# Routing tables of a mixture of experts in half precision with another layout, constant products during the first gather, and expert splits spread over seven tiles

## The diff under test

Three things change. The table operands that hold tile, slot, row number and probability remainder become float16, the constant counting grids are written out in full by GpSimd, and every table has the row group as its innermost dimension instead of the tile or slot; TensorE reads columns of those tables with a step. TensorE runs 36 products of constants, whose result nothing reads, after the row-number product. The low split of expert 3 moves behind tile 0 and the probability tables ahead of `low_x(0)`; the other low splits are distributed by piece over tiles 1 to 6 (`LOW_AFTER`, run behind the tile of that number), and ScalarE's high split of expert 6 moves from tile 3 to tile 4.

```diff
--- before.py
+++ after.py
@@ -45,8 +45,10 @@
 HALF = WE // 2
 READY = 3
 PEELED = 3
-HIGH_BEFORE = {2: 5, 3: 6, 5: 7}
-LOW_BEFORE = {1: 4, 3: 5, 4: 6, 6: 7}
+HIGH_BEFORE = {2: 5, 4: 6, 5: 7}
+LOW_AFTER = {0: ((3, 0), (3, 1)), 1: ((4, 0),), 2: ((4, 1), (5, 0)), 3: ((5, 1),), 4: ((6, 0), (6, 1)), 5: ((7, 0),),
+             6: ((7, 1),)}
+WARM = 36
 GAP_STEP = 6 * TOPK
 
 EPS_LN = 1e-5
@@ -143,9 +145,14 @@
         def pair(i):
             return h_flat[:, i * TOPK * NTOK:(i + 1) * TOPK * NTOK].rearrange("p (k i) -> p k i", k=TOPK)
 
-        top, pick, prob, pos, tile_of, slot_of, tile_x = (pair(i) for i in range(7))
+        top, pick, prob, pos, tile_x = (pair(i) for i in range(5))
         gap, ex, den = pair(7)[:, 0, :], pair(7)[:, 1, :], pair(8)[:, 0, :]
-        row_no, prob_lo = pair(9), pair(10)
+
+        def pair16(i):
+            return pair(5 + i // 2).rearrange("p k i -> p (k i)").bitcast(F16).rearrange(
+                "p (a k i) -> p a k i", a=2, k=TOPK)[:, i % 2, :, :]
+
+        tile_of, slot_of, row_no, prob_lo = (pair16(i) for i in range(4))
         at = 11 * TOPK * NTOK
         tab = h_flat[:, at:at + 3 * NT].rearrange("p (v t) -> p v t", v=3)
         te_f = h_flat[:, at + 3 * NT:at + 4 * NT]
@@ -164,12 +171,17 @@
         add_id = y_tmp[:, 0, 2 * NT:3 * NT].bitcast(U32)
         slot_w = y_tmp[:, 0, 0:NT]
         zeros = x_in[:, 0, :]
-        in_slot = x_in[:, :, :].rearrange("p t d -> p (t d)").bitcast(F16)[:, 0:TOPK * NTOK * P].rearrange("p (j m) -> p j m", m=P)
+        in_slot = x_in[:, :, :].rearrange("p t d -> p (t d)").bitcast(F16)[:, 0:TOPK * NTOK * P].rearrange(
+            "p (k m i) -> p k m i", k=TOPK, m=P)
         row_entry = xn[:, :, :].rearrange("p t d -> p (t d)").bitcast(F16)[:, 0:TOPK * NTOK * NT].rearrange(
-            "p (j t) -> p j t", t=NT)
-        prob_entry = second_space[:, :].bitcast(F16)[:, 0:TOPK * NTOK * 2 * NT].rearrange("p (j v t) -> p j v t", v=2, t=NT)
+            "p (t j) -> p t j", t=NT)
+        prob_entry = second_space[:, :].bitcast(F16)[:, 0:TOPK * NTOK * 2 * NT].rearrange("p (v t j) -> p v t j", v=2, t=NT)
         in_tile = wqT[:, :, :].rearrange("p t d -> p (t d)").bitcast(F16)[:, 0:TOPK * NTOK * NT].rearrange(
-            "p (j t) -> p j t", t=NT)
+            "p (t j) -> p t j", t=NT)
+
+        slot_grid = xqT[:, :, :].rearrange("p k m -> p (k m)").bitcast(F16)[:, 0:P * NTOK].rearrange("p (m i) -> p m i", m=P)
+        tile_grid = first_space[:, KD * S // 2:KD * S // 2 + 2 * D].bitcast(F16)[:, 0:NT * TOPK * NTOK].rearrange(
+            "p (t j) -> p t j", t=NT)
 
 
         XG = 3
@@ -205,7 +217,7 @@
             csmax_s csc_s crq_s aq_s cq_s tB tB_v tB_a cqT_s aqT_s cscbc_s mm2 y_s res_s
             r_stats r_aggr r_var_s r_rstd_s xn2_s xn2T_s logits logits_s router score_s x_out_s xn2_out_s gate_t_s
             wl0 wl1 wl0_late wl1_late whi_s wlo_s
-            rt exp_s used_s prefix table idx_s te_s table_free
+            rt exp_s used_s grid_s prefix table idx_s te_s table_free
             h_pad_s ix_s gather0 gather1 gather2 pXt x_hi_s x_lo_s up gate_s_s h_ready pTt h_hi_s h_lo_s down y_ready add0 add1 add2 init_s"""
         s = {k: sem(k) for k in names.split()}
         wl = [s["wl0"], s["wl1"]]
@@ -419,6 +431,10 @@
             second_rstd(B - 1)
 
 
+            g.iota(tile_grid, pattern=[[1, NT], [0, TOPK * NTOK]], base=0, channel_multiplier=0,
+                   allow_small_or_imprecise_dtypes=True).then_inc(s["grid_s"], 1)
+            g.iota(slot_grid, pattern=[[1, P], [0, NTOK]], base=0, channel_multiplier=0,
+                   allow_small_or_imprecise_dtypes=True).then_inc(s["grid_s"], 1)
             g.wait_ge(s["idx_s"], 2)
             g.wait_ge(s["xn2_out_s"], 16 * B)
             g.wait_ge(s["x_out_s"], 16 * B)
@@ -467,8 +483,8 @@
 
         @block.vector
         def _(v):
-            def split_low(e):
-                for n in range(2):
+            def split_low(e, halves=range(2)):
+                for n in halves:
                     v.wait_ge(s["whi_s"], 2 * e + n + 1)
                     v.scalar_tensor_tensor(out=piece(w_lo, e, n), in0=stage_of(e)[n], scalar=WSCALE,
                                            in1=piece(w_hi, e, n), op0=ALU.mult, op1=ALU.subtract).then_inc(s["wlo_s"], 1)
@@ -786,17 +802,16 @@
                                         op0=ALU.mult, op1=ALU.add))
 
             J = TOPK * NTOK
-            tile_b = tile_of[:, :, :].rearrange("p k i -> p (k i)").rearrange("p (j a) -> p j a", a=1).to_broadcast([P, J, NT])
-            iota_tb = iota_t[:, :].rearrange("p (a t) -> p a t", a=1).to_broadcast([P, J, NT])
-            step(v.tensor_tensor(in_tile, iota_tb, tile_b, ALU.is_equal))
-            row_b = row_no.rearrange("p k i -> p (k i)").rearrange("p (j a) -> p j a", a=1).to_broadcast([P, J, NT])
-            v.tensor_tensor(row_entry, in_tile, row_b, ALU.mult)
-            iota_pb = iota_p[:, :].rearrange("p (a m) -> p a m", a=1).to_broadcast([P, NTOK, P])
+            def by_row(ap, n):
+                return ap.rearrange("p k i -> p (k i)").rearrange("p (a j) -> p a j", a=1).to_broadcast([P, n, J])
+
+            v.wait_ge(s["grid_s"], 2)
+            step(v.tensor_tensor(in_tile, tile_grid, by_row(tile_of, NT), ALU.is_equal))
+            v.tensor_tensor(row_entry, in_tile, by_row(row_no, NT), ALU.mult)
             v.wait_ge(s["init_s"], 16)
             for k in range(TOPK):
-                slot_b = slot_of[:, k, :].rearrange("p (j a) -> p j a", a=1).to_broadcast([P, NTOK, P])
-                v.tensor_tensor(in_slot[:, k * NTOK:(k + 1) * NTOK, :], iota_pb, slot_b, ALU.is_equal
-                                ).then_inc(s["table_free"], 1)
+                slot_b = slot_of[:, k, :].rearrange("p (a i) -> p a i", a=1).to_broadcast([P, P, NTOK])
+                v.tensor_tensor(in_slot[:, k, :, :], slot_grid, slot_b, ALU.is_equal).then_inc(s["table_free"], 1)
 
             ends_b = n_ends[:, :].rearrange("p (a e) -> p a e", a=1).to_broadcast([P, NT, E])
             iota_te = iota_t[:, :].rearrange("p (t a) -> p t a", a=1).to_broadcast([P, NT, E])
@@ -834,12 +849,10 @@
                 v.tensor_tensor(h_lo[:, :, :].rearrange("p k m -> p (k m)"), pB[0][:, 0:HP],
                                 h_hi[:, :, :].rearrange("p k m -> p (k m)"), ALU.subtract).then_inc(s["h_lo_s"], 1)
 
+            for n_v, src in enumerate((p_hi[:, :, :], prob_lo)):
+                last = v.tensor_tensor(prob_entry[:, n_v, :, :], in_tile, by_row(src, NT), ALU.mult)
+            last.then_inc(s["table_free"], 1)
             low_x(0)
-            split_low(READY)
-            for n_v, src in enumerate((p_hi[:, :, :], prob_lo)):
-                prob_b = src.rearrange("p k i -> p (k i)").rearrange("p (j a) -> p j a", a=1).to_broadcast([P, J, NT])
-                last = v.tensor_tensor(prob_entry[:, :, n_v, :], in_tile, prob_b, ALU.mult)
-            last.then_inc(s["table_free"], 1)
             tile(0)
             v.wait_ge(s["table"], 2)
             step(v.tensor_copy(tab[:, 1:3, :], pY[1][:, 0:2 * NT].rearrange("p (v t) -> p v t", v=2)))
@@ -847,10 +860,11 @@
             step(v.tensor_tensor(slot_w, tab[:, 1, :], tab[:, 2, :], ALU.add))
             v.wait_ge(s["gate_t_s"], 1)
             v.tensor_scalar(slot_w, slot_w, gates_t[:, 1:2], 1.0 / WSCALE, ALU.mult, ALU.mult).then_inc(s["idx_s"], 1)
-            for t in range(1, E - 1):
-                if t in LOW_BEFORE:
-                    split_low(LOW_BEFORE[t])
-                tile(t)
+            for t in range(E - 1):
+                if t > 0:
+                    tile(t)
+                for e, n in LOW_AFTER[t]:
+                    split_low(e, [n])
             with v.Fori(E - 1, NT - 1) as t:
                 tile(t)
             tile(NT - 1, more=False)
@@ -1256,9 +1270,11 @@
             for j in range(TOPK * NTOK):
                 if j % NTOK == 0:
                     pe.wait_ge(s["table_free"], j // NTOK + 1)
-                last = pe.matmul(pH[1][:, 0:NT], in_slot[:, j, :], row_entry[:, j, :],
+                last = pe.matmul(pH[1][:, 0:NT], in_slot[:, j // NTOK, :, j % NTOK], row_entry[:, :, j],
                                  start=(j == 0), stop=(j == TOPK * NTOK - 1))
             last.then_inc(s["table"], 1)
+            for _ in range(WARM):
+                pe.matmul(pB[1][:, 0:P], ones[:, :], before[:, :], start=True, stop=True)
 
 
             def turn_x(t, j, count):
@@ -1314,7 +1330,8 @@
 
             pe.wait_ge(s["table_free"], TOPK + 1)
             for j in range(TOPK * NTOK):
-                last = pe.matmul(pY[1][:, 0:2 * NT], in_slot[:, j, :], prob_entry[:, j, :, :].rearrange("p v t -> p (v t)"),
+                last = pe.matmul(pY[1][:, 0:2 * NT], in_slot[:, j // NTOK, :, j % NTOK],
+                                 prob_entry[:, :, :, j].rearrange("p v t -> p (v t)"),
                                  start=(j == 0), stop=(j == TOPK * NTOK - 1))
             last.then_inc(s["table"], 1)
```

(1 more changed line is left out.)

## The computation

```python
x = x + tanh(g_xattn) * xattn(layernorm(x), side, ctx)     # int8 products with smoothing
scores = einsum('btd,ed->bte', xn, Wg)                     # xn = layernorm(x)
topk_s, topk_i = top_k(scores, 2)
w = softmax(topk_s) spread over the experts
for e in range(8):
    h = silu(xn @ W1[e].T) * (xn @ W2[e].T)                # 512 -> 352
    y = y + w[..., e:e+1] * (h @ W3[e].T)                  # 352 -> 512
x = x + tanh(g_ffn) * y
```

## The kernel as it stood

| what | value |
|---|---|
| median time | 521.84 us |
| profiled execution, its time | 519.52 us |
| its span | 517.4 us |
| PE busy | 382.3 us (74%) |
| DVE busy | 303.1 us (59%) |
| ACT busy | 186.5 us (36%) |
| POOL busy | 203.5 us (39%) |
| mean granted clock of TensorE | 0.895 |
| expert weights (1088 KB), issue to landing | 6.8 us |

### Profiler output for the unedited kernel

One profiled execution on the slowest core, in us unless ns is written; L12 is line 12 of the kernel. 1 busy time (PEld: TensorE's weight loads), 2 busy tenths in 40 slices (PEclk: granted clock), 3 DMA queues, 4 the chain that ended last, 5 costly groups with the idle time before them and its releaser, 6 DMA issues.

```text
span 517.4 us, 7947 instructions
## 1 busy us (share of the span) xinstructions
PE 382.3 (74%) x2313; PEld 251.4 (49%) x2314; DVE 303.1 (59%) x527; ACT 186.5 (36%) x302; POOL 203.5 (39%) x216
## 2 busy tenths in 40 slices
PE   0336456756664974441789999999999999999981
PEld 0234443644343543230455656666666666666650
DVE  4698999899999779858668542222222322222220
ACT  0334154234314535434155633333333333333320
POOL 2430565184347421401124554544444444444321
PEclk9999759886896887675699999999999999999997
DMA  6916514731541162690766645444444455444333
GB/s 247 427 67 257 201 41 163 243 125 41 185 180 41 46 219 73 260 348 6 243 208 180 139 74 99 82 81 81 84 82 86 80 87 90 84 82 87 69 42 41
DMA packets 19313, 68.15 MB, mean 132 GB/s; under 512 B 2464, under 2 KB 2464, under 8 KB 15200
## 3 DMA queue, kind: packets, MB, share of 16 engines
q0 software_dynamic: 8736, 20.45, 22.0%
q1 hardware_dynamic: 6864, 40.13, 20.8%
q10 hardware_dynamic: 3696, 7.34, 3.7%
HBM read 49.04 MB, written 18.87 MB: 131 GB/s over the span
## 4 chain that ended last, share of the span: by engine, by line
PE 51%; DVE 25%; issue 10%; POOL 6%; DMA 3%; ACT 2%; POOLq 0%; ACTq 0%; DVEq 0%
PE pH L1284 24%; PE pY L1301 13%; DVE w_lo L473 5%; PE pA L1268 3%; POOL w_hi L384 2%; PE pA L1060 2%; POOL w_hi L363 2%; PE pB L1170 2%; PE pB L1292 2%; PE pY L1177 2%; DVE r_st L643 1%; DVE xn L523 1%; DVE xn L499 1%; PE pB L1060 1%; DVE ax L505 1%
## 5 line engine op out<-in xcount | busy, mean ns | idle before, releaser
L1284 PE MATMUL pH<-w_hi,first_space 128*128 x624 | 148.4, 317 | 4.0 <-DVE first_space L823 4.0
L1284 PE MATMUL pH<-w_lo,first_space 128*128 x312 | 98.6, 316 | 0.0
L1284 PEld LDWEIGHTS pH<-w_hi,first_space 128*128 128x128 f16 x624 | 61.6, 99 | 36.9 <-issue 5.8
L1301 PE MATMUL pY<-w_hi,first_space 128*128 x234 | 76.0, 379 | 1.5 <-DVE first_space L834 1.5
L829 DVE SCALAR_TENSOR_TENSOR csc_bc<-pH,first_space 128x352 f32<-128x352 f32 x39 | 20.4, 524 | 93.7 <-ACT first_space L1012 93.7
L432 POOL DMA_INDIRECT rows<-x_in,turn_ix x33 | 56.4, 1708 | 17.4 <-issue 17.4
L834 DVE TENSOR_TENSOR first_space<-pB,first_space 128x384 f16<-128x384 f32 x39 | 21.7, 558 | 64.2 <-ACT first_space L1016 64.2
L1012 ACT ACTIVATE first_space<-pH 128x352 f32<-128x352 f32 x39 | 18.1, 463 | 106.4 <-PE pH L1284 102.1
L1060 PE MATMUL pA<-ident,xn 128*128 128x128 f32 x128 | 26.2, 374 | 33.1 <-DVE xn L536 19.5
L1022 ACT ACTIVATE x_in<-pY,y_tmp 128x512 f32<-128x512 f32 x39 | 26.8, 687 | 56.3 <-PE pY L1301 56.3
L1301 PE MATMUL pY<-w_lo,first_space 128*128 x117 | 44.4, 379 | 0.0
(11 more groups left out here) (190 smaller groups left out, 654.5 us busy)
## 6 DMA issues: line engine op xcount, KB each, us to landing
w_stage<-wexp SPq DMA_DIRECT2D x12, 1088.0 KB, 6.8
x_in<-x_t SPq DMA_DIRECT2D x4, 1024.0 KB, 9.3
w_hi<-w_turned SPq DMA_DIRECT2D x4, 1024.0 KB, 6.2
w_hi<-w_t SPq DMA_DIRECT2D x4, 1024.0 KB, 4.8
w_hi<-x_t SPq DMA_DIRECT2D x4, 1024.0 KB, 5.3
rows<-w_hi ACTq DMA_DIRECT2D x4, 1024.0 KB, 4.5
xn_rows<-w_lo ACTq DMA_DIRECT2D x3, 1024.0 KB, 6.7
w_hi<-wexp SPq DMA_DIRECT2D x2, 1088.0 KB, 6.0
```

The source lines that it names most:

```text
L1284: last = pe.matmul(pH[part][:, 0:H], xs[:, k, :], weights(ws, e, lo, lo + H), start=(k == 0 and m == 0), stop=(k == KD - 1 and m == 2))
L1301: last = pe.matmul(pY[0][:, :], hs[:, k, :], weights(ws, e, lo, lo + D), start=(k == 0 and m == 0), stop=(k == KH - 1 and m == 2))
```

## Measured

The edit cost 2.8% of the run time.

The changed kernel takes 535.25 us (median of four runs, 534.69 to 535.5) against 521.47 us of the kernel before, a ratio of 1.0285 with a 95% interval of 1.0241 to 1.0328. (The ratio is not the quotient of the two medians, which is 1.0264. The kernel before was measured again with each group of experiments, at medians of 519.47 to 521.47 us, so kernels are best compared by their ratios.) The forecast was 524.5 us. The profiled executions have spans of 532.6 and 517.4 us, so they show the loss too: 15.2 us.

The account below looks back on a forecast made before the run. VectorE was taken to set the pace from the last scores to the steady expert tiles, TensorE behind at 6.29 us a tile; -5.5 + 4 + 3.4 + 3.9 - 3.2 = +2.6 us gave 524.5 us, range 520.5 to 528.5.

Parts of the forecast that it names:

- the head: Ahead of tile 1: tile 1's gated product should come 5.5 us earlier.
- the split of expert 3 that leaves the way of the probability tables: Ahead of tile 1: expert 3's split (4.75 us), now after tile 0, no longer delays the probability tables.
- Expert 5's high split waits for its reloaded stage: Ahead of tile 2's gate: stage reloaded some 6 us later, so ScalarE's high split waits; about 4 us lost.
- Expert 7's high split waits for expert 6's low split: Tile 5's gate waits through 4.75 + 2 us; tile 4 to 5 grows from some 6.3 to 9.7 us, 3.4 lost.
- Tile 7's up product waits for the piece that is split behind tile 6: Ahead of tile 7's up product: it waits for expert 7's second half; 3.9 us lost.
- Some tiles give back: Tiles 3, 5 and 6: about 3.2 us regained, as a 2.4 us half fits VectorE's idle 2.75 us.
- The rival way: Tiles and head: ScalarE and loads absorb late splits, head gains its full 6 us, time 518.5 us; chance of faster 0.22.

## Review

### Why the prediction was wrong

The direction and the main cause were right, the size was not: 524.5 us were forecast, 535.25 measured, and the range ended at 528.5. The main cause of the slowdown is the new order of the expert weights' low splits (VectorE's part of splitting each float32 weight into two halves), which makes ScalarE and TensorE wait between tiles 1 and 7. Put back into the old order, with all else of the change in place, the kernel takes 522.77 us (ratio 1.0076, 1.0047 to 1.0104) instead of 535.25 (ratio 1.0285, 1.0241 to 1.0328); and the new order alone (with the probability tables a place earlier), in the kernel before, makes it 530.03 us (ratio 1.0206, 1.0176 to 1.0235). The two ratios add up to 2.82% of the 2.85%, so about three quarters of the loss are the order's and one quarter is the rest of the change. Both runs move ScalarE's high split of expert 6 along with the low splits; which single moves cost what was tested for the last one only.

The forecast was a sum: 5.5 us gained ahead of tile 1 (the head), 8.1 us lost net in tiles 1 to 7. The traces give 2.5 us lost ahead of tile 1 and 12.8 us lost in the tiles, counted by the gated product that VectorE makes once in every tile; "tile 1 to 2" is the time from one to the next. The head's 5.5 us were the author's estimate, and no run shows them, nor what they hold for the faster tables, the strided reads and the constant products; in their place the runs showed 3.4 us gained in the tables, 3.8 us lost in the two routing products and nothing gained in tile 0's up product. The step taken from the earlier trace rows, the split of expert 3 that leaves the way of the probability tables, was right: with the new order alone tile 1 came 1.1 us earlier. Step by step:

1. *The tables in half precision, with the row group innermost.* They gained 3.4 us. The tile and row tables went from 1.46 to 0.81 us each, a factor of 1.8, and the two slot tables from 4.49 to 2.35 together, a factor of 1.9. The first probability table shows the layout without the change of type: it multiplies the same two half-precision operands in both kernels, and went from 1.46 to 0.81 us. What the type does by itself was not tested.

2. *The new work on GpSimd* (forecast: nothing, it was not in the sum). This is the first error of the head. The two grids, 1.36 and 2.69 us, were written while VectorE ran the last normalization of the rows, whose four operations took 5.11 us instead of 1.92 (one of them 2.71 us, as long as the second grid, where one took 0.54 before); the last scores came 2.9 us later. With only the two grids added to the kernel before, the same operations took 5.12 us, and the kernel 525.14 us (ratio 1.0101, 1.0071 to 1.0132). The head's gain in the tables was spent before the tables began: the first gather started at 243.38 us, and at 243.32 before.

3. *Strided reads in the routing products.* They lost some 3.8 us. On the way to the first gather the row-number product lost some 0.5 us. The probability product went from 1.35 to 4.62 us, 3.3 us lost, and it stands on the chain of tile 1: tile 0 to 1 grew from 9.02 to 11.93 us (11.35 to 11.43 in executions whose clock stayed at 1.00 there). A load went from 98 to 146 ns, and 32 of them took 4.46 us instead of 1.22. But the row-number product, with the same loads at 148 ns, needs 82 ns for a pair of load and product and the probability product 144 ns. What differs is the streamed operand, 39 and 78 columns that now lie 64 bytes apart. Which of the two reads sets the pace was not tested. The step is 32 bytes in the loads and 64 in the streamed operand; both were contiguous before.

4. *The constant products ahead of tile 0.* They gained nothing in tile 0's up product. They brought the granted clock from 0.50 to 1.00 (1.00 from 245 to 248 us; without them it was 0.50 from the first gather to the up product), but they ended 1.4 us before the turning of the first rows, a further pause of 1.5 us followed it, and tile 0's up product ran at a mean granted clock of 0.57, as before. Without them the kernel took 534.70 us, a ratio of 1.0265 whose interval (1.0215 to 1.0316) holds the 1.0285 with them.

5. *Expert 5's high split waits for its reloaded stage* (forecast: 4 us lost). Right, a little smaller: the second half waited 1.77 us for the transfer and tile 1 to 2 grew from 5.87 to 9.07 us, 3.2 lost.

6. *Expert 7's high split waits for expert 6's low split* (forecast: 3.4 us lost). Right: ScalarE waited 3.01 and 0.32 us, tile 4 to 5 grew from 6.05 to 9.84 us, 3.8 lost.

7. *Tile 7's up product waits for the piece that is split behind tile 6* (forecast: 3.9 us lost). The wait was 3.95 us, as forecast, but the tile lost 6.4 us (12.08 for 5.71). The product behind the wait ran in 5.4 us instead of 3.6, much of it at a granted clock of 0.50. With constant products in the wait the clock stayed at 1.00 and the tile took 10.30 us, so some 1.8 us are the slow clock, a term that the forecast did not have. With that piece split one tile earlier the wait was gone, the tile took 6.29 us, and the kernel 528.79. The rest of the difference is that the tile had been 0.6 us shorter than the steady 6.29 in the kernel before.

8. *Some tiles give back* (forecast: 3.2 us gained in "tiles 3, 5 and 6"; the times that held a whole low split before, and can give back, are 2 to 3, 3 to 4 and 5 to 6). Missed: they gave back 0.5 us. Two of them ran at a mean clock of 0.78 and 0.76 where the kernel before had 1.00, and in the third TensorE was busy without a pause. In an execution without the constant products, with the waits in the same places, the clock stayed at 1.00 in these tiles and they gave back 3.9 us (6.83, 6.13 and 5.71 us for 7.96, 6.83 and 7.78). That the clock makes the difference is read from these two executions; no edit tests it.

So every wait that the forecast placed was there, and tiles 1 to 2 and 4 to 5 lost what it said within 0.8 us. The tiles' error of 4.7 us (12.8 for 8.1) is 2.5 us in tile 6 to 7 and 2.7 us not given back (point 8), less 0.4 us by which points 5 and 6 together came out smaller; most of it is TensorE's clock behind the waits, for which the forecast had no term. The head's error of 8 us can't be divided term by term, since no run shows the 5.5 us. What the traces show lost there is GpSimd's writing (3.1 us from the normalization to the last scores) and the strided reads (3.8 us). The rival way, in which late splits are absorbed because each wait overlaps the next, did not come true: removing a single wait moved the time by about 6 us. The rows of the kernel before that bear on points 2 and 3 were there to read: what VectorE does in the very moment at which GpSimd becomes free (the normalization's 1.92 us), and that a pair of load and product took 42 ns where one load takes 98 ns, which only overlap allows.

What is left open: with the old order restored the median is 3 us above that of the kernel before, while from the last normalization to tile 7 the traces differ by 1.0 us. The execution traced there reached the normalization 2.4 us later, behind code that is the same, and such late executions make up some 1.4 us behind it (52.77 us against 54.16 from the normalization to tile 1 in two kernels with the same code up to there). So the rest of the change may cost up to 2.4 us by the traces, an estimate, and why some executions reach the normalization 2 to 3 us later stays open. Why the same idle time of 3.9 us ahead of tile 7 let the clock fall in one kernel and not in another was not settled either.

### What to carry to other kernels

When work is moved between engines and tiles, write down for each piece its last reader and the first wait that holds it: a split that only just fits behind tile 6 is useless if tile 7's product starts before it. A piece has three deadlines here: the product that reads it (a wait of 3.95 us), the load that reuses its stage (1.77 us), and the split that overwrites that stage (3.01 us). A layout that makes VectorE's operations faster is to be priced at every reader too, here at TensorE's weight loads and at the operand that it streams (3.4 us gained in the tables, 3.8 us lost in the routing products), and "free" work on GpSimd is to be placed where it does not stretch VectorE's, as it did here from 1.92 to 5.11 us.

### What the runs showed of the hardware

- Two GpSimd writes of 1.36 and 2.69 us stretched four VectorE operations from 1.92 to 5.11 us (5.12 with nothing else changed).
- On VectorE, the product of two half-precision operands into a table of 128x1248 took 1.46 us with the row group as its outer dimension and 0.81 us with it innermost (the first probability table).
- Weight loads of 128 half-precision columns at a step of 32 bytes took 148 ns each at a granted clock of 0.50, 146 ns at 0.81 and 142 ns at 1.00 (the last with the splits in their old order); contiguous ones took 112 ns at 0.50 and 98 ns at 1.00.
- With both reads strided (loads at 32 bytes, streamed operand at 64), a pair of load and product took 82 ns for 39 streamed columns (granted clock 0.50) and 144 ns for 78 (0.81; 142 ns at 1.00); with both contiguous it took 45 ns (0.50) and 42 ns (1.00).
- After 3.95 us of idle time TensorE's granted clock fell from 1.00 to 0.50 inside the next product (5.4 us for 3.6); in another kernel it stayed at 1.00 after the same idle time. With 64 constant products in the gap it stayed up. In the changed kernel it was also low (0.78 and 0.76 over tiles 2 to 3 and 5 to 6) after idle times of 1.57 and 2.77 us.
